# Attention and feed-forward block on eight cores: PSUM units of three or four banks, and a first feed-forward layer in float32r products

## What was changed

The 96 banks are cut into 30 units. Units 2, 4, 6, 10, 18 and 20 have four banks, the others three. Even units start at bank 3 (a long one fills banks 3 to 6, so takes in aux, and its scores wait for aux's last reader), odd ones at bank 0. The ring of E has 24 slots instead of 21, and a unit that would pass its end starts at slot 0. Which products with values are held back by a unit, and behind which unit the other work goes, is given anew.

The first feed-forward layer, a float32 product, becomes three float32r products: weights and rows are each split into a rounded part and the rest (a VectorE subtraction each), and rounded x rounded, rest x rounded and rounded x rest are summed in PSUM. In the tail the products with rounded rows of the first two chunks go ahead of those with the rest. VectorE's statistics of the second layernorm are a function of their own, before or behind that subtraction.

```diff
--- before.py
+++ after.py
@@ -34,7 +34,7 @@
 PAIRS = (H - HG) // 2
 GP = HG // 2
 HALF = 512
-UNIT_BANKS = 3
+SHORT, LONG = 3, 4
 BUFFERS = 2
 
 
@@ -77,8 +77,9 @@
 
 
 
-FIRST_RING, FIRST_AT, RING = 7, 6, UNIT_BANKS * BUFFERS
-E_BANKS = 21
+FIRST_RING, FIRST_AT = 7, 6
+LONG_AT, SHORT_AT = 3, 0
+E_BANKS = 24
 O_BANK = 7
 
 
@@ -107,28 +108,47 @@
 BLOCKS = [(G, list(range(jt, jt + OWN // width_of(G)))) for G in range(1, len(OUTPUTS))
           for jt in range(0, TILES, OWN // width_of(G))]
 SEQUENCE = [(b, h) for b in range(len(BLOCKS)) for h in range(HG)]
-UNITS = [range(at, at + UNIT_BANKS) for at in range(0, len(SEQUENCE), UNIT_BANKS)]
+
+
+LONG_UNITS = (2, 4, 6, 10, 18, 20)
+
+
+def units():
+    made, slot = [], SEQUENCE_SLOT
+    at = 0
+    while at < len(SEQUENCE):
+        u = len(made)
+        banks = min(LONG if u in LONG_UNITS else SHORT, len(SEQUENCE) - at)
+        if slot + banks > E_BANKS:
+            slot = 0
+        made.append((range(at, at + banks), LONG_AT if u % BUFFERS == 0 else SHORT_AT, slot))
+        at, slot = at + banks, slot + banks
+    return made
+
+
+SEQUENCE_SLOT = HG * TILES % E_BANKS
+UNITS = units()
 LAST_UNIT = len(UNITS) - 1
-SEQUENCE_BANK, SEQUENCE_SLOT = 3, 12
+PLACE = {s: (bank + i, slot + i, u) for u, (unit, bank, slot) in enumerate(UNITS) for i, s in enumerate(unit)}
 
 
 def bank_of(s):
-    return (SEQUENCE_BANK + s) % RING
+    return PLACE[s][0]
 
 
 def slot_of(s):
-    return (SEQUENCE_SLOT + s) % E_BANKS
-
-
-
-HELD_BACK = (2, 4, 5, 8, 11, 13, 14, 16, 19)
-DONE_BY = {u: [b for b in range(len(BLOCKS)) if (HG * b + HG - 1) // UNIT_BANKS + (b in HELD_BACK) == u] for u in range(len(UNITS))}
+    return PLACE[s][1]
+
+
+
+HELD_BACK = (5, 11, 12, 19)
+DONE_BY = {u: [b for b in range(len(BLOCKS)) if PLACE[HG * b + HG - 1][2] + (b in HELD_BACK) == u] for u in range(len(UNITS))}
 
 
 EXPS = [(first_banks(jt)[run[0]], len(run), first_slots(jt)[run[0]], slice(0, HALF), jt + 1) for jt in range(TILES) for run in first_runs(jt)]
 FIRST_EXPS = [sum(len(first_runs(j)) for j in range(jt)) for jt in range(TILES + 1)]
 
-EXPS += [(bank_of(unit[0]), UNIT_BANKS, slot_of(unit[0]), columns, TILES + u + 1) for u, unit in enumerate(UNITS)
+EXPS += [(bank, len(unit), slot, columns, TILES + u + 1) for u, (unit, bank, slot) in enumerate(UNITS)
          for columns in ([slice(0, HALF)] if u < LAST_UNIT else [slice(0, QW), slice(QW, HALF)])]
 
 
@@ -141,19 +161,19 @@
 UNSHIFTED = FIRST_EXPS[AHEAD]
 
 
-OUT_AT = [18, 22]
-LOW_RANK_AT = 3
+OUT_AT = [14, 20]
+LOW_RANK_AT = 6
 FIRST_SPLIT = 5
 
 
 
 PIECES = [(0, None)] + [(jt, half) for jt in range(1, TILES) for half in range(QN)]
-BEHIND_TILE = [0, 1, 1, 2, 2, 2, 2]
+BEHIND_TILE = [0, 1, 1, 1, 2, 2, 2]
 BEHIND_FIRST_UNIT, BEHIND_RING = 2, 1
-BEHIND_UNIT = {0: 2}
-W_AT = [15, 11]
-FFN_T_AT = 25
-FFN_H_AT = [26, 28]
+BEHIND_UNIT = {0: 3}
+W_AT = [12, 10]
+FFN_T_AT = 22
+FFN_H_AT = [24, 26]
 WARM_UP = [12, 6]
 
 
@@ -237,7 +257,7 @@
 
         wfc = sb("w_fc", [P, HC, C])
         wpj = sb("w_proj", [P, HID])
-        W1 = sb("W1", [P, HID])
+        W1 = [sb(f"W1_part{i}", [P, HID], F32R) for i in range(2)]
         W2 = sb("W2", [P, HC, C])
         above, below = sb("w_above", [P, 2, HID]), sb("w_below", [P, 2, HID])
 
@@ -252,7 +272,7 @@
 
 
         centred = sb("centred", [P, OT, C])
-        fT = sb("fT", [P, QN, QW])
+        fT = [sb(f"fT_part{i}", [P, QN, QW], F32R) for i in range(2)]
         relu = sb("relu", [P, QN, HC, QW])
         relu2 = sb("relu2", [P, QN, HC, QW])
         projected = sb("projected", [P, QT_TILES, C])
@@ -305,7 +325,9 @@
         s_w1 = sem("s_first_layer_centred")
         s_fn = sem("s_ffn_rows")
         s_fT = sem("s_ffn_transposed")
-        s_fTc = sem("s_ffn_transposed_copied")
+        s_fTr = sem("s_ffn_transposed_rounded")
+        s_fTc = sem("s_ffn_transposed_rest")
+        s_w1r = sem("s_w1_rounded")
         s_fc = sem("s_ffn_hidden")
         s_relu = sem("s_ffn_relu")
         s_relu2 = sem("s_ffn_relu2")
@@ -496,7 +518,7 @@
                                      bias=shift_all[:, 0:1] if n < UNSHIFTED else 0.0).then_inc(s_E, 1)
 
             act.wait_ge(s_fT, 2)
-            nc.scalar.copy(fT[:, 1, :], tail_t).then_inc(s_fTc, 1)
+            nc.scalar.copy(fT[0][:, 1, :], tail_t).then_inc(s_fTr, 1)
             for c in range(HC):
                 act.wait_ge(s_fc, 2 + c + 1)
                 nc.scalar.activation(relu[:, 1, c, :], tail_h[c], ACT.Relu).then_inc(s_tail_relu, 1)
@@ -618,7 +640,7 @@
                     made(last)
 
             def score(u):
-                places = [(s, *SEQUENCE[s]) for s in UNITS[u]]
+                places = [(s, *SEQUENCE[s]) for s in UNITS[u][0]]
                 for _, b, h in places:
                     G, tiles = BLOCKS[b]
                     g, _ = OUTPUTS[G]
@@ -693,7 +715,15 @@
                 last.then_inc(s_fT, 1)
 
             def hidden(f, c, ps):
-                return nc.tensor.matmul(ps, W1[:, P * c:P * (c + 1)], fT[:, f, :], start=True, stop=True)
+                rounded_rows(f, c, ps)
+                return rest_of_rows(f, c, ps)
+
+            def rounded_rows(f, c, ps):
+                for part in range(2):
+                    nc.tensor.matmul(ps, W1[part][:, P * c:P * (c + 1)], fT[0][:, f, :], start=part == 0, stop=False)
+
+            def rest_of_rows(f, c, ps):
+                return nc.tensor.matmul(ps, W1[0][:, P * c:P * (c + 1)], fT[1][:, f, :], start=False, stop=True)
 
             def project(f, t, c, ps):
                 return nc.tensor.matmul(ps, relu2[:, f, c, P * t:P * (t + 1)], W2[:, c, :], start=c == 0, stop=c == HC - 1)
@@ -761,6 +791,8 @@
             for u in range(len(UNITS)):
                 pe.wait_ge(s_E, FIRST_EXPS[TILES] + u + 1)
                 if u + BUFFERS < len(UNITS):
+                    if u + BUFFERS in LONG_UNITS:
+                        pe.wait_ge(*turn[0])
                     score(u + BUFFERS)
                 first_values(BEHIND_UNIT.get(u, 0))
                 other_work(u)
@@ -784,9 +816,14 @@
             ffn_transpose(1, tail_t)
             project(0, 1, 2, late_p[1])
             project(0, 1, 3, late_p[1]).then_inc(s_fp, 1)
+            pe.wait_ge(s_fTr, 2)
+            rounded_rows(1, 0, tail_h[0])
+            rounded_rows(1, 1, tail_h[1])
             pe.wait_ge(s_fTc, 2)
-            for c in range(HC):
-                hidden(1, c, tail_h[c]).then_inc(s_fc, 1)
+            rest_of_rows(1, 0, tail_h[0]).then_inc(s_fc, 1)
+            rest_of_rows(1, 1, tail_h[1]).then_inc(s_fc, 1)
+            hidden(1, 2, tail_h[2]).then_inc(s_fc, 1)
+            hidden(1, 3, tail_h[3]).then_inc(s_fc, 1)
             for c in range(HC):
                 pe.wait_ge(s_relu2, 2 + c + 1)
                 for t in range(QT_TILES):
@@ -1071,21 +1108,33 @@
                 nc.vector.scalar_tensor_tensor(out=wfc[:, :, :], in0=wsum[:, :].rearrange("p (t o) -> p t o", o=1).to_broadcast([P, HC, C]),
                                                scalar=-1.0 / C, in1=wfc[:, :, :], op0=ALU.mult, op1=ALU.add).then_inc(s_w1, 1)
 
-            def ffn_variance(f):
+            def ffn_statistics(f):
                 tiles = slice(QT_TILES * f, QT_TILES * (f + 1))
                 dve.wait_ge(s_fn, f + 1)
                 for t in range(OT)[tiles]:
                     mc.then(nc.vector.bn_stats(fbn[:, t, :], centred[:, t, :]))
                 mc.ready()
+
+            def ffn_variance(f):
+                tiles = slice(QT_TILES * f, QT_TILES * (f + 1))
                 for t in range(OT)[tiles]:
                     mc.then(nc.vector.bn_aggr(fmv[:, t, :], fbn[:, t, :]))
                 mc.ready()
                 mc.link(nc.vector.tensor_scalar(fvar[:, tiles], fmv[:, tiles, 1:2].rearrange("p t o -> p (t o)"), EPS, None, ALU.add))
                 nc.vector.reciprocal(finv[:, tiles], fvar[:, tiles]).then_inc(s_finv, 1)
 
+            def rest_of_transposed(f, ps):
+                dve.wait_ge(s_fTr, f + 1)
+                nc.vector.tensor_tensor(out=fT[1][:, f, :], in0=ps, in1=fT[0][:, f, :].bitcast(F32), op=ALU.subtract).then_inc(s_fTc, 1)
+
             def copy_weights(i):
                 dve.wait_ge(s_wt, 2 - i)
-                nc.vector.tensor_copy(W1[:, :] if i == 0 else W2[:, :, :].rearrange("p c n -> p (c n)"), aux_ps).then_inc(s_wd, 1)
+                if i == 1:
+                    nc.vector.tensor_copy(W2[:, :, :].rearrange("p c n -> p (c n)"), aux_ps).then_inc(s_wd, 1)
+                else:
+                    nc.vector.tensor_copy(W1[0][:, :], aux_ps).then_inc(s_w1r, 1)
+                    dve.wait_ge(s_w1r, 1)
+                    nc.vector.tensor_tensor(out=W1[1][:, :], in0=aux_ps, in1=W1[0][:, :].bitcast(F32), op=ALU.subtract).then_inc(s_wd, 1)
 
             def hidden_relu(i):
                 half = slice(HC // 2 * i, HC // 2 * (i + 1))
@@ -1114,12 +1163,16 @@
             evacuate(1)
             add_attention(1)
             dve.wait_ge(s_fT, 1)
```

(6 more changed lines are left out.)

## The program it belongs to

```python
# x: (4, 1024, 128) float32; 16 heads of 8 channels
def attention(x, rotation, entangle):            # x is the layernorm of the input
    q, k, v = x * rotation, x * entangle, x       # per head
    return softmax(q @ k.T / sqrt(8)) @ v
def bitlinear(x, w):
    scale = clip(mean(abs(w), axis=1), 1e-5)
    return x @ (clip(round(w / scale), -1, 1) * scale).T
def ffn(x):                                       # x is a layernorm again
    h = bitlinear(x, w_fc) + gate * (x @ v.T @ fast_b.T @ u.T)   # 128 -> 512
    r = maximum(h, 0)
    return bitlinear(r * r, w_proj)               # 512 -> 128
x = x + attention(layernorm(x)); x = x + ffn(layernorm(x))
```

## Where the time went without the edit

| | us |
|---|---|
| median of 3 runs | 84.95 |
| lowest, highest | 84.69, 84.95 |
| the profiled execution | 84.98 |
| its span on the slowest core (core 5) | 83.3 |
| spans of the eight cores | 81.9 to 83.3 |
| busy in that span: PE | 75.9 |
| PEld (weight load, overlaps PE) | 36.4 |
| DVE | 40.2 |
| ACT | 69.0 |
| POOL | 20.9 |

### One profiled run, no edit

The page is one execution under the profiler, slowest core; times in us unless marked ns, Lnnn a source line. Parts: engine busy times, 40 slices in busy tenths (PEclk is TensorE's granted clock), DMA queues, the critical chain, the costliest instruction groups (busy, mean ns, idle before and its releaser), DMA issues.

```text
span 83.3 us, 1919 instructions; the slowest of 8 cores (81.9 to 83.3 us)
## 1 busy us (share of the span) xinstructions
PE 75.9 (91%) x793; PEld 36.4 (44%) x793; DVE 40.2 (48%) x118; ACT 69.0 (83%) x69; POOL 20.9 (25%) x40
## 2 busy tenths in 40 slices
PE   2997888799999999996999999999999999999960
PEld 1331532123444333521234555464555556567950
DVE  3778999999993000084003303046251560529550
ACT  1957748999999999999999999999998997801720
POOL 5539103039369999500000000000000000000030
DMA  0929200069697985000000000000000000000004
GB/s 2 212 41 200 77 0 12 0 79 152 138 140 206 151 176 113 0 4 0 8 0 0 0 0 8 0 0 0 0 8 0 0 0 8 0 0 0 0 0 126
DMA packets 3803, 3.87 MB, mean 46 GB/s; under 512 B 1472, under 2 KB 2896, under 8 KB 3792
## 3 DMA queue, kind: packets, MB, share of 16 engines
q1 hardware_dynamic: 3360, 3.39, 21.0%
q10 hardware_dynamic: 432, 0.33, 2.1%
HBM read 1.09 MB, written 0.26 MB: 16 GB/s over the span
## 4 chain that ended last, share of the span: by engine, by line
ACT 51%; PE 33%; DMA 5%; DVE 4%; issue 2%; PEldq 1%; SPq 0%; DVEq 0%; PEld 0%; ACTq 0%
ACT E L495 47%; PE psum L653 14%; DMA X<-in_x 5%; PE psum L634 5%; PE psum L696 5%; PE psum L699 3%; PE psum L563 3%; ACT XN L475 2%; ACT squares L480 1%; PE psum L692 1%; PE psum L669 1%; ACT XT L481 1%; PEldq L729 1%; DVE bn L825 1%; DVE o_sb L1034 1%
## 5 line engine op out<-in xcount | busy, mean ns | idle before, releaser
L495 ACT ACTIVATE E<-psum 128x1536 f32<-128x1536 f32 (+3 forms) x47 | 54.8, 1360 | 0.8 <-PE psum L634 0.7
L653 PE MATMUL psum<-E,V 128*32 128x256 f32 (+1 forms) x440 | 33.6, 420 | 0.0
L634 PE MATMUL psum<-QT,KT 32*128 32x256 f32 (+1 forms) x160 | 16.1, 361 | 0.7 <-ACT E L495 0.6
L653 PEld LDWEIGHTS psum<-E,V 128*32 128x32 f32 x440 | 11.3, 109 | 11.9 <-issue 4.8
L634 PEld LDWEIGHTS psum<-QT,KT 32*128 32x128 f32 x160 | 8.5, 182 | 15.5 <-ACT E L495 14.3
L458 POOL TENSOR_TENSOR y<-projected,X 128x256 f32<-128x256 f32 x1 | 0.7, 726 | 45.2 <-ACT projected L507 45.2
L518 PE MATMUL psum<-warm 128*128 128x512 bf16 x18 | 6.8, 548 | 1.8 <-DVE warm L818 1.5
L1034 DVE COPY o_sb<-psum 128x256 f32<-128x256 f32 (+1 forms) x3 | 1.5, 514 | 10.5 <-PE psum L653 10.5
L1062 DVE COPY low_rank<-psum 128x512 f32<-128x512 f32 x1 | 0.7, 692 | 9.8 <-PE psum L675 9.8
L495 ACT ACTIVATE E<-psum,shift_all 128x512 f32<-128x512 f32 (+1 forms) x4 | 4.1, 1116 | 1.5 <-PEq L737 1.5
L436 POOL COPY V<-XN 128x128 f32<-128x128 f32 (+1 forms) x6 | 2.7, 485 | 8.7 <-DVE QS L951 4.7
(11 more groups left out here) (118 smaller groups left out, 83.1 us busy)
## 6 DMA issues: line engine op xcount, KB each, us to landing
KT<-KS SPq DMA_DIRECT2D x6, 256.0 KB, 4.8
QT<-QS SPq DMA_DIRECT2D x6, 128.0 KB, 4.7
X<-in_x SPq DMA_DIRECT2D x2, 128.0 KB, 3.8
X<-in_x ACTq DMA_DIRECT2D x2, 128.0 KB, 4.0
w_fc<-in_L_ffn_w_fc SPq DMA_DIRECT2D x1, 256.0 KB, 3.9
w_proj<-in_L_ffn_w_proj SPq DMA_DIRECT2D x1, 256.0 KB, 4.6
out<-y SPq DMA_DIRECT2D x1, 128.0 KB, 1.8
out<-y SPq DMA_DIRECT2D x1, 64.0 KB, 1.7
```

Of the source, the lines that this page charges most:

```text
L495: nc.scalar.activation(E[:, at:at + banks, columns], scores[:, :, columns], ACT.Exp, bias=shift_all[:, 0:1] if n < UNSHIFTED else 0.0).the ...
L634: last = nc.tensor.matmul(bank(bank_of(s))[:, width * i:width * (i + 1)], KT[rows, g - 1, P * jt:P * (jt + 1)], QT[rows, g - 1, P * q[0]:P ...
L653: last = nc.tensor.matmul(o_bank[VW * h:VW * (h + 1), columns], V[:, jt, HG * g + h, :], E[:, at, width * i + of_unit.start:width * i + of ...
```

## A guess before measuring

The prediction took ScalarE and TensorE as full together in the loop, with only the tail counting after it. About 0.3 us from the loop and 0.2 us from the tail gave -0.5 us: 84.45 us, range 83.7 to 85.3.

## On the chip

Change in run time: -1.0%.

| | before, us | after, us |
|---|---|---|
| median of 13 runs each | 84.95 | 83.95 |
| lowest, highest | 84.32, 85.91 | 83.63, 84.47 |
| forecast | | 84.45 (83.7 to 85.3) |
| fifth exponential's start to the last one's end, median of 8 cores | 55.65 | 54.91 |
| last product with values to the end, median of 8 cores | 9.54 | 9.47 |

The ratio is 0.9896, with a 95% interval of 0.9869 to 0.9924: about 0.9 us faster (0.65 to 1.1).

What follows compares the result with a forecast made beforehand.

Steps and rivals of the forecast that it cites:

- both engines full: From 19 us, ScalarE and TensorE are full together; both shrink alike, so the loop ends about 0.3 us earlier.
- the terms for the units: ScalarE's exponentials in the loop: same columns in two instructions fewer, about 0.18 us each, saving some 0.35 us.
- TensorE's term: TensorE's work in the loop: cheaper float32r hidden products save about 0.08 us each, 0.3 us in all.
- the hidden layer in the loop: Hidden products of 0.53 us in the loop fall to 0.85 as three float32r products, saving 0.3 us.
- the tail: After the loop: cheaper hidden products save 0.3 us, of which 0.2 us is left after a later ReLU and weight loads.
- the later ReLU: In the tail: the first ReLU starts later, which with four extra weight loads leaves 0.2 of 0.3 us gain.
- Cost nothing: Aux bank's waits, earlier transposes and the other schedule should cost nothing, for VectorE has long gaps.
- the way to a slower kernel: Four-bank unit or early transpose stalls TensorE, ScalarE gaps 0.2 to 0.4 us, hidden products weight-load bound: 85.4 us; slower 0.18.

## Review

### Why the direction was right and the main cause was missed

**The main cause of the result.** The loop ends when TensorE is through with its work (before, TensorE is behind in the last third of the loop), and the change takes work from TensorE. The stretch from the fifth exponential to the end of the last, the loop, fell from 55.65 to 54.91 us, 0.74 of the about 0.9 us gained. Of this, 0.31 us is the first feed-forward layer in float32r products (55.34 us with that part alone) and 0.44 us the new units with their places (55.21 us with that part alone). The units gain because scoring four banks takes TensorE 0.435 us, the same as three, each head having its own 32 rows of the array: two units fewer take 0.87 us away. With the long units cut back to three banks and the rest of the change kept as nearly as it can be, the loop took 55.63 us.

**Which engine bounds the loop.** The prediction called both engines full and let the loop shrink with both alike. That was wrong. Busy TensorE in a profile is no proof of a bound, for weight loads for scores waited 14.3 us in all for exponentials before (from 17 to 82 us; us in total, times, longest):

```profile
PEld psum L634 <- ACT E L495: 14.3, 27, 0.9
```

Nor is a gapless ScalarE: when one product with values was moved from between the first scores to behind the first unit, ScalarE reached 61 us 0.07 us later in the loop, and the loop still took 55.62 us. What tells is where the chain of waits leaves ScalarE for the last time, at 55.3 us before and 58.5 us after, and how much TensorE still waits. When the long units 10, 18 and 20 had one bank scored twice, 0.7 us in all, the loop grew by 0.42 us: TensorE had 0.46 us of waits left there, which took up their part, and a new one of 0.18 us arose. When units 2, 4 and 6 had it, the loop grew by nothing.

**The step that failed: the terms for the units.** The prediction gave the units 0.35 us, all from two ScalarE instructions fewer at 0.18 us each, and named no saving in the scores. On ScalarE the instruction is worth much less. From start to start three banks take 1.330 us, and four 1.757 us: 0.427 us a bank and 0.048 us an instruction, so 0.1 us for two. The 0.18 us came from dividing the busy times of two groups by their counts. Records of neighbours overlap by some 0.15 us (1.49 us long, 1.33 us from start to start); in a run of units that overlap is counted once, while single banks stand between instructions of other groups and keep it in theirs. The Trainium skill ("ScalarE: Activation LUTs", section "What ACT_TABLE_LOAD costs") has 0.833 ns an element, which is 0.427 us for 512; the measured 0.427 us a bank agrees. What failed with it is TensorE's term, which held the cheaper hidden products alone and put the 0.87 us of scores at nothing. That three banks leave a row group idle was readable before: the scores of a unit had six products in 0.43 us, in three of four groups of 32 rows. And the float32r scores of the first head group, which fill all four, took 0.97/3 = 0.32 us for each round of four products of 512 columns, so a fourth product at a time did not look dear.

**The step that held: the hidden layer in the loop.** The ratio of 0.85 between three float32r products and a float32 one was taken from the scores of the first head group, where both kinds occur. It gave 0.3 us; TensorE's time for a pair of hidden products fell from 1.06 to 0.90 us, and with only these products changed the loop lost 0.31 us.

**The step that failed: the tail.** The prediction left 0.2 us there. The tail went from 9.54 to 9.47 us, less than it varies between cores. The hidden layer itself got 0.25 us shorter (1.99 us before; after, from 75.21 to the end of its last record at 76.95), but the second layer started as late after its start: after, it waits for the first ReLU and square, not for the last hidden product. The prediction had the later ReLU, but not that the second layer starts by it. Core 5 after:

```profile
75.21 0.73 PE L723 MATMUL psum<-fT_part,W_part 128*128 128x256 f32 x4
75.78 0.46 PE L726 MATMUL psum<-fT_part,W_part 128*128 128x256 f32 x2
76.16 1.21 ACT L524 ACTIVATE relu<-psum 128x256 f32<-128x256 f32 x4 [1.00 <-PE psum L726]
76.58 1.42 DVE L1180 TENSOR_TENSOR relu<-relu,psum 128x256 f32<-128x256 f32 x4 [0.33 <-ACT relu L524]
77.05 1.86 PEld L729 LDWEIGHTS psum<-W,relu 128*128 128x128 f32 x16 [0.31 <-DVE relu L1180]
77.05 2.05 PE L729 MATMUL psum<-W,relu 128*128 128x128 f32 x16
```

The first chunk is ready only after the four rounded products and its rest, so the first ReLU starts 0.95 us after the hidden layer's start; before, where the first float32 product came first, it started after 0.74 us (76.68 to 77.42). The second layer follows 1.84 us after the start of the hidden layer, before 1.83 us. TensorE has an idle 0.31 us for weight loads ahead of it that was not there before.

**The places of the other work.** "Cost nothing" was not borne out. The prediction put them at nothing, as VectorE has long gaps. With units of three banks and the float32r layer in both, the new places gave a loop of 55.63 us, the old ones 55.34 us. They cost about 0.3 us there (the held-back products are not all in the same place as in the full change, so this is near but not exact), and the long units more than pay for it: 0.72 us from 55.63 to 54.91. So the long units alone bring 0.72 of the 0.87 us of saved scores; some of the savings fall early, where TensorE waits anyway, but what each unit brings was not measured. Less the 0.29 us of the places this is 0.43 us, as the units and places measured together. One price can be seen in the kernel after: the exponential at 46.71 us waits for its scores, and two exponentials take 0.4 us more than before. It is the kind of gap that the prediction named as the way to a slower kernel, with TensorE behind on its own work instead of waiting for VectorE. Which of the moved pieces makes it was not tried.

**The number.** 84.45 us was forecast and 83.95 us came, so the gain of the medians, 1.0 us, is twice the forecast 0.5. The loop gave 0.74 us where 0.3 was forecast, because TensorE lost the 0.87 us of scores beside the 0.31 us of the layer, less what the places cost; the tail gave 0.07 us where 0.2 was forecast. What is left of the gain lies ahead of the fifth exponential or in the spread of the runs and is not explained. The time lies inside 83.7 to 85.3 us because that range is wide, and not because the sum is sound: it lacks its largest term, and its term for the tail is too large.

### What to carry to other kernels

Ask of each group of small products how much of the array it fills, not how many products it has: where every head has its own 32 rows, a unit of four costs what a unit of three costs. In a loop in which two engines look full, find the point where the chain of waits changes over for the last time, and the waits that the engine behind has left ahead of it. Here 0.32 us of hidden products taken away behind that point shortened the loop by 0.31 us, while 0.7 us added ahead of it first filled the waits that were left: 0.42 us came through late, nothing early. Do not trust the absence of gaps alone: an exponential that started 0.3 us late showed none, only its distance from the one before. And where runs differ by 0.8 us, compare a stretch between two events of one core, which repeated here to 0.07 us.

### What the hardware showed that was not expected

Three float32r products of 256 columns took 0.85 of the one float32 product that they replace (0.90 against 1.06 us for two hidden products), although they need three records with a weight load each where that one has two. And repeating one bank's scores in a row group in use cost 0.24 us, while a fourth bank in a free group cost nothing.

The core with the lower clock, core 6 of the kernel after, lost its time in one place. Windows of that core (us, busy PE, PEld, DVE, ACT, POOL, then PEclk, DMA share, GB/s):

```profile
10.00:11.00 1.00, 0.77 (x13) 0.31 (x10) 0.93 (x3) 0.90 (x3) 0.00 (x0) 1.00 0.00 0
11.00:12.00 1.00, 1.00 (x8) 0.40 (x8) 0.93 (x5) 0.15 (x1) 0.00 (x0) 0.58 0.00 0
12.00:13.00 1.00, 1.00 (x12) 0.60 (x8) 0.97 (x5) 0.00 (x0) 0.68 (x2) 0.50 0.00 0
...
14.00:15.00 1.00, 1.00 (x6) 0.21 (x3) 0.98 (x1) 1.00 (x1) 0.00 (x0) 0.72 0.00 0
```

The granted clock fell within the microsecond from 11 us (0.58 of full on average), stood at its lower level of 1.2 GHz from 12 to 14 us, and was back at 2.4 GHz within the one from 14 us (0.72 on average). Ahead of the fall TensorE had been busy with short transposes and small products with gaps between them (0.77 of the microsecond before). The same instructions ran on core 5, whose clock did not fall, so the trace does not say why. The first sixteen score records took 3.69 us there against 2.21 us on core 5. Its loop took 54.95 us, like the others.
